# The pass over w_proj in a gated-scan and ternary-MLP kernel: order of its loads and stores, its rate, and where the next chunk's transposing loads stand

### Which function is being tuned?

```python
def ternarize_weight(w):
    abs_mean = jnp.maximum(jnp.mean(jnp.abs(w)), 1e-05)
    thr = 0.7 * abs_mean
    q = jnp.where(w > thr, one, jnp.where(w < -thr, -one, 0))
    return w + stop_gradient(q * abs_mean - w)      # = q * abs_mean

def attn(x, W, b):                                  # W is 4096 x 2048
    gates, values = split(einsum('btc,dc->btd', x, W) + b, 2)
    gates, values = sigmoid(gates), tanh(values)
    return associative_scan(over t: h = g * h_before + v)

def ffn(x, w_fc, w_proj):                           # 5120 x 2048, 2048 x 5120
    h = einsum('bsd,hd->bsh', x, ternarize_weight(w_fc))
    h = square(relu(h))
    return einsum('bsh,dh->bsd', h, ternarize_weight(w_proj))

x = x + layernorm(attn(layernorm(x), W, b))         # x: 16 x 2048 x 2048
x = x + layernorm(ffn(layernorm(x), w_fc, w_proj))
```

### What does the change do?

In the second reading of w_proj, the slab loads are put into SyncE's queue ahead of the store of the pair before, where they came behind it. The rate at which preparation steps are handed out goes from 0.95 to 0.85 per product pair for the absolute values, and from 0.74 to 0.62 for the ternary part. Steps may now be handed out in the last chunk too, up to and with the pair of tiles i = 6; what remains is done there, and the first five loads of finished w_proj pieces (`w7_in`) come one pair of tiles later, after i = 5, where they stood at the start of that chunk. The eight transposing loads of the next chunk stood at the steps of products 2 and 3 in four successive pairs of tiles; they now stand at eight steps in five pairs.

```diff
+X3_AT = ((1, 2), (1, 4), (2, 6), (3, 2), (3, 4), (4, 6), (5, 2), (5, 4))
...
         phase[0] = "tern"
         for n in range(2 * HT):
+            slab_ahead(n, 240)
             if n and n % 2 == 0:
                 do("pj_store", n // 2 - 1)
-            slab_ahead(n, 240)
             if n == 0:
                 do("pj_sign", 0)
             do("pj_tern", n)
...
-                    prep_two(0.95)
+                    prep_two(0.85)
...
     for q in range(NF):
         end = q == NF - 1
-        if end:
-            drain(PREP2)
-            for m, c in ((3, 0), (3, 1), (1, 0), (1, 1), (5, 0)):
-                do("w7_in", m, c)
...
             for m in seven(q, i):
-                if not end:
-                    prep_two(0.95 if phase[0] == "abs" else 0.74)
+                if not end or i > 5:
+                    prep_two(0.85 if phase[0] == "abs" else 0.62)
...
                 at = order.index(i)
-                if not end and 1 <= at <= 4 and m in (2, 3):
-                    do("x3_in", q + 1, 2 * (at - 1) + (m == 3))
+                if not end and (at, m) in X3_AT:
+                    do("x3_in", q + 1, X3_AT.index((at, m)))
...
             if end:
                 past = lambda g: [("seven", q, g, 4)]
+                if i == 6:
+                    drain(PREP2)
+                elif i == 5:
+                    for m, c in ((3, 0), (3, 1), (1, 0), (1, 1), (5, 0)):
+                        do("w7_in", m, c)
                 if i == 4:
```

### What did one profiled run look like?

One profiled execution on the slowest core, in us unless ns is written; L12 is line 12 of the kernel. 1 busy time (PEld: TensorE's weight loads), 2 busy tenths in 40 slices (PEclk: granted clock), 3 DMA queues, 4 the chain that ended last, 5 costly groups with the idle time before them and its releaser, 6 DMA issues.

```text
span 3051.4 us, 49251 instructions; the slowest of 8 cores (3019.7 to 3051.4 us)
## 1 busy us (share of the span) xinstructions
PE 2951.0 (97%) x17764; PEld 1759.0 (58%) x17764; DVE 1743.1 (57%) x2553; ACT 1172.6 (38%) x1851; POOL 277.1 (9%) x438
## 2 busy tenths in 40 slices
PE   6999999999999998998999799999999999999998
PEld 5888989898998643443443344444444444444443
DVE  3365566777777565646897653324444544554454
ACT  4445665555554455654544443331111111111111
POOL 0011111111111110000000000000000000000000
PEclk8889999999999999999999899999999999999999
DMA  9879988887888899789669735335323333333332
GB/s 285 248 231 279 285 289 246 262 244 241 255 269 218 272 269 277 220 233 255 199 195 257 229 104 191 119 110 202 118 99 108 126 121 96 116 123 119 104 113 78
DMA packets 297985, 595.37 MB, mean 195 GB/s; under 512 B 141328, under 2 KB 187536, under 8 KB 283664
## 3 DMA queue, kind: packets, MB, share of 16 engines
q1 hardware_dynamic: 263152, 432.81, 49.1%
q0 software_dynamic: 34592, 159.40, 14.0%
HBM read 397.62 MB, written 163.05 MB: 184 GB/s over the span
## 4 chain that ended last, share of the span: by engine, by line
PE 78%; DMA 8%; DVE 5%; SPq 4%; issue 3%; ACT 2%; POOL 0%; DVEq 0%; ACTq 0%; POOLq 0%
PE psA L1008 25%; PE psA L1094 16%; PE psB L1094 16%; PE psB L1077 9%; PE psA L1077 9%; DMA slab<-wpj 6%; SPq L914 3%; PE psB L1033 2%; DVE q L1221 1%; PE psA L1051 1%; DVE st L1105 1%; DVE q L1232 1%; DVE zb L1275 0%; SPq L860 0%; DVE st L1157 0%
## 5 line engine op out<-in xcount | busy, mean ns | idle before, releaser
L1008 PE MATMUL psA<-xnT,wt 128*128 128x256 bf16 x8192 | 939.2, 278 | 3.2 <-ACT xnT L1404 1.9
L1008 PEld LDWEIGHTS psA<-xnT,wt 128*128 128x128 bf16 x8192 | 815.2, 100 | 109.8 <-issue 4.3
L1094 PE MATMUL psA<-w,hs 128*128 128x512 fp8e4 x1600 | 351.2, 379 | 0.0
L1094 PE MATMUL psB<-w,hs 128*128 128x512 fp8e4 x1600 | 351.2, 379 | 0.0
L1149 DVE TENSOR_TENSOR_SCAN hTr<-gt,hTr 128x256 f32<-128x256 f32 x246 | 181.5, 742 | 281.5 <-ACT hTr L1419 276.6
L1077 PE MATMUL psB<-xq,wr 128*128 128x512 bf16 x1208 | 281.4, 383 | 24.5 <-ACT zb L1480 24.4
L1077 PE MATMUL psA<-xq,wr 128*128 128x512 bf16 x1224 | 281.6, 385 | 16.3 <-ACT zb L1480 16.3
L1094 PEld LDWEIGHTS psA<-w,hs 128*128 128x128 bf16 x1600 | 156.6, 98 | 188.8
L1094 PEld LDWEIGHTS psB<-w,hs 128*128 128x128 bf16 x1600 | 156.5, 98 | 188.8
L1414 ACT ACTIVATE gt<-psA,bT_sb 128x256 f32<-128x256 f32 x256 | 119.9, 468 | 302.4 <-PE psA L1008 293.7
L1077 PE MATMUL psB<-xt,wr 128*128 128x512 bf16 x992 | 226.4, 380 | 6.7 <-ACT zb L1480 5.1
(11 more groups left out here) (104 smaller groups left out, 3090.8 us busy)
## 6 DMA issues: line engine op xcount, KB each, us to landing
slab<-wfc SPq DMA_DIRECT2D x160, 512.0 KB, 6.6
slab<-wpj SPq DMA_DIRECT2D x160, 512.0 KB, 5.8
h_s<-hst POOLq DMA_DIRECT2D x80, 512.0 KB, 7.2
pc<-h_s SPq DMA_DIRECT2D x64, 640.0 KB, 5.0
xr<-x POOLq DMA_DIRECT2D x32, 1024.0 KB, 9.4
x_s<-xr POOLq DMA_DIRECT2D x32, 1024.0 KB, 7.4
xb<-x_s SPq DMA_DIRECT2D x64, 512.0 KB, 4.7
out<-xb POOLq DMA_DIRECT2D x62, 512.0 KB, 3.2
```

Source lines behind the costliest of these rows:

```text
L1008: mm = e.matmul(bank[:, role * CHA:(role + 1) * CHA], wt[:, j, role, ct * P:(ct + 1) * P], xnT[k % 2][:, ct, :], start=(ct == 0), stop=(ct ...
L1094: mm = e.matmul(bank, rows[:, ht, :], w7[m, c][:, ht, :], start=(ht == 0), stop=(ht == HH - 1))
```

### What were the times without the change?

| | before |
|---|---|
| time, median of 3 (lowest to highest) | 3047.27 us (3043.64 to 3061.86) |
| the profiled execution's own time | 3052.98 us |
| its span on the slowest core (core 5) | 3051.4 us |
| spans of the 8 cores | 3019.7 to 3051.4 us |
| mean granted TensorE clock of core 5 | 0.981 |
| TensorE matmul busy | 2951.0 us, 97% |
| VectorE, ScalarE, GpSimd busy | 57%, 38%, 9% |
| DMA, mean over the span | 195 GB/s |
| DMA share, 1083 to 1220 us, 1800 to 2072 us | 0.98, 0.35 |

### What did the forecast say?

From about 1083 us on it took TensorE's own matmul pace as the bound, with 70 us lost above it; 8 plus 27 us back gave 3047 - 35 = 3012 us, range 2990 to 3036.

### What happened to the run time?

The kernel now needs 1.6% less time.

| | before | after |
|---|---|---|
| time of each run | 3043.64, 3047.27, 3047.26, 3061.86 us | 2999.99, 3002.50, 3011.13, 3154.24 us |
| median of all four runs | 3047.27 us | 3006.82 us |
| profiled execution's own time | 3052.98 us | 2999.99 us |
| span of the slowest core | 3051.4 us (core 5) | 2998.5 us (core 1) |
| mean span of the 8 cores, profiled execution | 3036.5 us | 2989.2 us |

The ratio of after to before is 0.9843, with a 95% interval of 0.9811 to 0.9874: the kernel is 1.6% faster, 48 us of 3047 by the ratio.

A forecast was written before the change was run, and what follows sets the result against it.

The forecast's parts named there:

- The bound and the prize: From about 1083 us on, TensorE's own 0.2155 us a matmul bounds; the 70 us lost above it are all to win.
- How much comes back: About half of 70 us: 8 of 16.3 in the first stretch, where only the rate helps, 27 of the other 53.7.
- what the queue already delivered: Ternary slabs go from one per 4.66 to 5.57 us; 80 of them took about 437 us, 5.46 each.
- The way down to TensorE: ScalarE stands still 134.5 us for slabs and does PSUM copies behind that in order; TensorE waits on the copies.
- Moving slab loads ahead of stores: SyncE's queue stands 185.3 us on a pair's last sum, the store preceding the next load; moving frees the loop of both.
- matter as much: Slower preparation rates: absolute values from one slab per 3.63 to 4.06 us, ternary slabs from 4.66 to 5.57 us.
- Spreading the transposing loads: These hold the queue a median of 6.5, up to 13.8 us; spread, two no longer fall on one ring of three slabs.
- The way to a slower kernel: Slab pass stays bound by DMA latency, five w_proj loads (6.6 MB) land late: about 3055 us; slower by over 1%: 0.06.

### Why was the forecast right in direction and too small in size?

**Main cause.** The preparation of w_proj was asked for faster than its slabs could come, and TensorE waited for the difference, through ScalarE. Slower rates alone (0.85 and 0.62 steps per product pair for 0.95 and 0.74, and with them the end of the preparation in the last chunk) gave a ratio of 0.9881 (0.9824 to 0.9938) and took 39.1 of the 47.3 us that the whole change takes from the up-projection (means of 8 cores: 1043.6 us before, 1004.5 with the rates alone, 996.3 with everything).

**The bound and the prize: right.** The forecast took TensorE's own pace as the floor, 0.2155 us a matmul, and found 70 us above it on the slowest core. After the change 17 us are left there and 3 us are lost in the last chunk, so 50 of the 52.9 us between the two slowest spans (3051.4 and 2998.5 us) were won on this loss. The down-projection did not move: 979.6 us on the slowest core before and 979.7 us after.

**How much comes back: wrong, and this is the term that failed.** The forecast took back "about half of the 70 us": 8 of the 16.3 us lost from 1083 to 1220 us, and 27 of the 53.7 us lost from there to 1800 us. The first was well sized (7.5 us: 16.3 before, 8.8 after). Of the 53.7 us only 0.6 + 2.5 + 5.0 = 8.1 us were left, so 45.6 us came back, not 27; with the 3.1 us now lost in the last chunk it is still 42.5. The time forecast, 3012 us, was 35 us below before; the ratio puts the gain at 48 us. No row gave the half, and it was the wide range, 2990 to 3036 us, that held the measured times.

**Why half was too little.** The forecast said that the new plan asks for a ternary slab every 5.57 us, "what the queue already delivered", and gave 5.46 us for that. It had divided 437 us by 80, and no row shows those 437 us. The signs themselves ran from 1357.5 to 1773.9 us on that core, 416.4/79 = 5.27 us apart. Asked every 4.66 us at TensorE's full pace, the slabs came every 5.27, with TensorE waiting; the new plan asks 0.3 us less often than that. The 5.27 us are not a fixed limit: with the slab loads moved ahead of the stores and the rates kept, the signs came 403.2/79 = 5.10 us apart on the slowest core. After the change the signs ran from 1380.8 to 1827.8 us, 447.0/79 = 5.66 us apart, near the 5.57 asked for. The lines of the sign, in its 80 instances, before, with the loads alone moved, and after:

```profile
L1463 ACT ACTIVATE q<-slab,amc x80: 1132/1148/1178, 1357.5 to 1773.9; 128x1024 fp8e4<-128x1024 f32 x80
L1463 ACT ACTIVATE q<-slab,amc x80: 1132/1149/1178, 1361.9 to 1765.1; 128x1024 fp8e4<-128x1024 f32 x80
L1465 ACT ACTIVATE q<-slab,amc x80: 1132/1149/1179, 1380.8 to 1827.8; 128x1024 fp8e4<-128x1024 f32 x80
```

Late slabs also reached TensorE less often: it waited for ScalarE's copies 50.1 us before, 26.9 with the rates alone and 17.7 with everything (each on the slowest core). The loss beside the ternary part fell from 52.5 to 17.9 us with the rates alone (means of 8 cores).

**The way down to TensorE: right.** The forecast had the sign wait for a slab, the PSUM copy stand behind the sign, and TensorE wait for the copy. Of the 50.1 us (21 waits) that TensorE waited for these copies before, 29.1 us (6 waits) came beside or right behind a sign's wait for a slab and 10.9 us (5 waits) beside or right behind such a wait of the absolute values. One such stall before held the sign 12.43 us and TensorE 8.52 us. It also cost speed after it, which the forecast priced within the 70 us but did not name: the next 16 matmuls took 6.31 us instead of 3.62, at a granted clock of 0.57.

**Moving slab loads ahead of stores: overrated.** It was said to take sum and store out of the loop "at no added work", and the rates to "matter as much"; alone the order shortened the up-projection by 9.3 us and the rates by 39.1. Alone it gave a ratio of 0.9959 (0.9938 to 0.9979), about 12 us. The wait changed its place: the slab waits of the sign fell from 141.1 to 43.6 us, while waits for the stores, which free the two buffers of results, went from 0 to 71.0 us. SyncE's queue waited no less: for VectorE's ternary values and sums it stood 226 us before (185.3 + 40.9) and 281 us after (177.4 + 103.7), each on the slowest core, so its 185 us were no measure of what could be won. On top of the other parts it moved the up-projection by 4.1 us (1000.4 to 996.3), which the timed runs don't resolve.

**Spreading the transposing loads: no effect alone.** The forecast expected that two would then no longer fall on the same ring of three slabs. The ratio was 0.9994 (0.9963 to 1.0025). They hold the queue as long as before (median 7.0 us after, 6.5 before), and with slabs asked for faster than they come, where they stand makes no difference that shows. With the slower rates the up-projection was 4.1 us shorter with them spread (1004.5 to 1000.4), unresolved in time as well.

**The way to a slower kernel did not come.** The forecast named one: the five first loads of finished w_proj pieces, now issued later, land late. That would have shown as a wait of TensorE at its first w_proj matmul. On the slowest core the matmuls run on without one, in the timeline after:

```profile
2015.38 3.62 PE L1079 MATMUL psB<-xt,wr 128*128 128x512 bf16 x16
2018.83 6.42 PE L1096 MATMUL psA<-w,pc 128*128 128x512 fp8e4 x29
```

**What stays open.** How the gain divides between the two rates: one at a time, on another chip, the ternary rate shortened the mean span by 27.6 us and the absolute one by 19.0 us, the latter from two runs. What set the 5.27 us a slab, DMA bandwidth (busy share 0.79 in that part) or latency of loads that stand in one queue, was not tried. Nor was the continuation into the last chunk, with the five later loads, tried apart from the rates.

### What carries over to other kernels?

Where a background stream shares in-order engines with the main work, compare the interval that the plan asks for with the interval between its instructions in the trace (first to last start, over count minus one). If the second is clearly longer (here 5.27 against 4.66 us), look for the main engine's waits on the shared ones, and try asking a little less often, into a stretch with idle DMA, before reordering: here that took 39 us off the up-projection, and the order 9 us. When a load is moved ahead of a store in one queue, look for what the store sets free.

### What did the runs show of the hardware that was not expected?

A transposing load of 128 x 2048 bf16 (512 KB) held SyncE's queue for 2.2 to 13.8 us at issue (median 6.5 before, 7.0 after) and landed after a median of 10.7 us before and 11.6 us after, while a plain slab load of 512 KB held the same queue for a median of 0.5 us before and landed after a median of 5.8 us before and 5.4 us after. The Trainium skill (DMA: Bandwidth & Descriptors, DMA Transpose (X-bar)) says that the plain transposing DMA is issued from SyncE or ScalarE only. This kernel issues all of them on SyncE's queue, among the slab loads and stores; the trace shows the store at 1685.36 us starting only after the transposing load that held the queue from 1674.76 us for 10.50 us.

The same kernel differed from chip to chip by more than some parts of the change: the kernel before had a median of 3050.52 us on one chip (13 runs) and 3067.67 us on another (7 runs).
